# Attention streams with 16 heads of 8 dimensions: full-height products moved behind the second score pairs, normalisation in the third quarter with one reciprocal, output and value projections side by side in one bank

**Profile.** One profiled execution on the slowest core, in us unless ns is written; L12 is line 12 of the kernel. 1 busy time (PEld: TensorE's weight loads), 2 busy tenths in 40 slices (PEclk: granted clock), 3 DMA queues, 4 the chain that ended last, 5 costly groups with the idle time before them and its releaser, 6 DMA issues.

```text
span 2802.2 us, 58934 instructions
## 1 busy us (share of the span) xinstructions
PE 2419.7 (86%) x24102; PEld 1546.8 (55%) x24102; DVE 1731.0 (62%) x4132; ACT 1144.5 (41%) x1655; POOL 914.9 (33%) x1092
## 2 busy tenths in 40 slices
PE   4767898898699769999999999999978775998999
PEld 3734667777355435555555555555545554565776
DVE  3786444442677668788788787887846455673111
ACT  3024222322133225556555655565534322333333
POOL 0235222222566434444444444444411001330000
PEclk8578899998799969999999999999989787998999
DMA  3034212221010000000000000000000001000000
GB/s 124 1 106 165 82 50 82 59 75 52 27 35 27 8 1 2 5 2 4 4 2 5 2 5 2 5 2 5 2 1 1 1 1 61 2 2 1 1 8 8
DMA packets 71528, 71.91 MB, mean 26 GB/s; under 512 B 51040, under 2 KB 64480, under 8 KB 68832
## 3 DMA queue, kind: packets, MB, share of 16 engines
q1 hardware_dynamic: 68944, 66.36, 7.3%
q10 hardware_dynamic: 2320, 1.79, 0.2%
HBM read 43.90 MB, written 24.25 MB: 24 GB/s over the span
## 4 chain that ended last, share of the span: by engine, by line
PE 73%; DVE 11%; issue 6%; POOL 4%; ACT 3%; DMA 1%; POOLq 0%; SPq 0%; DVEq 0%; PEldq 0%; ACTq 0%; another core or an unknown queue 0%
PE turned L472 12%; PE values L450 11%; PE pair L415 6%; PE pair L1450 4%; PE turned L1432 4%; PE misc L540 3%; PE values L795 2%; PE turned L778 2%; PE misc L567 2%; PE turned L478 2%; PE misc L521 2%; PE misc L504 2%; PE pair L431 1%; PE misc L843 1%; ACT PX L580 1%
## 5 line engine op out<-in xcount | busy, mean ns | idle before, releaser
L614 DVE TENSOR_REDUCE negM<-pair 128x2 bf16<-128x512 f32 x1152 | 745.4, 692 | 251.6 <-PE pair L415 197.9
L580 ACT ACTIVATE PX<-turned 128x1024 f32<-128x1024 f32 (+1 forms) x640 | 606.7, 1000 | 480.5 <-PE turned L472 274.1
L472 PE MATMUL turned<-qs,qk 32*128 32x256 f32 (+1 forms) x5120 | 364.9, 399 | 9.8 <-ACT PX L580 3.2
L450 PE MATMUL values<-PX,values_of_heads 128*32 128x256 f32 (+1 forms) x4608 | 360.1, 385 | 0.3 <-ACT PX L580 0.3
L739 POOL TENSOR_TENSOR qk_bf<-mix,head_mask 128x1024 bf16<-128x1024 f32 x80 | 151.6, 1895 | 480.3 <-ACT mix L589 417.8
L472 PEld LDWEIGHTS turned<-qs,qk 32*128 32x128 f32 x5120 | 237.5, 186 | 85.7 <-issue 45.3
L415 PE MATMUL pair<-kf_bf,qk_bf 32*128 32x256 bf16 x2048 | 237.7, 273 | 6.9 <-DVE negM L614 5.4
L415 PEld LDWEIGHTS pair<-kf_bf,qk_bf 32*128 32x128 bf16 x2048 | 108.2, 93 | 154.7 <-issue 78.6
L720 POOL TENSOR_SCALAR qs<-mix,keep 128x256 f32<-128x256 f32 x160 | 148.1, 934 | 99.5 <-PE turned L472 88.2
L722 POOL TENSOR_SCALAR qk<-mix,head_mask,setup_sum 128x256 f32<-128x256 f32 x320 | 173.3, 554 | 0.0
L891 DVE TENSOR_REDUCE negM<-pair 128x2 bf16<-128x512 f32 x128 | 82.8, 692 | 116.5 <-PE pair L765 116.5
(11 more groups left out here) (451 smaller groups left out, 4165.5 us busy)
## 6 DMA issues: line engine op xcount, KB each, us to landing
values_of_heads<-relay_on SPq DMA_DIRECT2D x16, 576.0 KB, 4.6
relay_mixed<-mix SPq DMA_DIRECT2D x8, 640.0 KB, 3.0
PX<-relay_mixed SPq DMA_DIRECT2D x8, 640.0 KB, 4.3
relay_on<-late SPq DMA_DIRECT2D x4, 1152.0 KB, 5.2
relay_on<-mix SPq DMA_DIRECT2D x4, 1152.0 KB, 5.2
relay_v<-V64s SPq DMA_DIRECT2D x4, 1040.0 KB, 5.5
relay_v<-late SPq DMA_DIRECT2D x4, 1040.0 KB, 5.4
V64s<-relay_v SPq DMA_DIRECT2D x4, 1040.0 KB, 7.4
```

The source lines that it names most:

```text
L450: mm = pe.matmul(outs[r], V8[:, v % 2, t, 4 * r + ORDER[k], :], source[:, t * S:(t + 1) * S - q0], start=first, stop=last and not A.gp is ...
L472: mm = pe.matmul(outs[t][r], km[u % 2][strip(r), ORDER[k], t * P:(t + 1) * P], qs[u % 2][strip(r), k // 2, first[t]:S], start=t == 0, stop ...
L580: act.activation(PX[:, slot:slot + 2, 0:cols], ST[half][:, :, 0:cols], ACT.Exp, scale=8 ** -0.5).then_inc(done["ex_exped"], 1)
L614: ins = dve.tensor_reduce(M, PAIR[:, i, :].rearrange("p (t s) -> p t s", t=NT), X_AXIS, ALU.max, negate=True)
```

**Old kernel.**

| what | value |
|---|---|
| time, median of 3 runs | 2784.8 us |
| profiled execution: its own time, its span | 2803.97 us, 2802.2 us |
| busy, whole span | PE 2419.7 us (86%), DVE 1731.0 (62%), ACT 1144.5 (41%), POOL 914.9 (33%) |
| busy, 1200 to 1400 us (expert stream) | PE 191.39 of 200, DVE 159.71, ACT 119.34, POOL 88.63; granted clock 1.00 |
| granted clock, whole span | 0.916 |

**Computes.**

```python
# layer 1, experts: each of the 8 experts is an attention of its own, weighed by a gate per token
def expert_step(acc, params):
    qw, qb_, kw, kb_, vw, vb_, ow, ob_, g = params
    q = (x @ qw.T + qb_).reshape(B, S, H, Dh).transpose(0, 2, 1, 3)      # H = 16, Dh = 8
    k = (x @ kw.T + kb_).reshape(B, S, H, Dh).transpose(0, 2, 1, 3)
    v = (x @ vw.T + vb_).reshape(B, S, H, Dh).transpose(0, 2, 1, 3)
    scores = jnp.einsum('bhqd,bhkd->bhqk', q, k) * scale
    p = jax.nn.softmax(scores, axis=-1)
    o = jnp.einsum('bhqk,bhkd->bhqd', p, v)
    o = o.transpose(0, 2, 1, 3).reshape(B, S, E) @ ow.T + ob_
    return (acc + o * g[..., None], None)
# layer 1, cross attention: the same with an additive mask, and attn * group_prob behind the softmax
# layer 3: the same with rotary q and k, and a causal mask
```

**Modification.** On PE: the projections of q and k (for the rotary stream, of q and its swapped form) move from the end of quarter 1 to the end of quarter 0; the turned outputs, the turned maxima of quarter 2 and the output projection move from between the value halves to behind the second score pair of their quarter; the turning of the normalised outputs moves from the end of quarter 2 to between the value halves of quarter 3. The v projection writes the upper half of `misc` right behind the output projection in the lower half, under one semaphore. On DVE: the reciprocal, in one instruction for both tiles, and the gate, in one, stand at the start of quarter 2, and the two products with them behind the first maxima of that quarter; the turned maxima are taken in quarter 3, and the output and v projections at the start of the next step. On ACT: the bias copies of q and k move to quarter 0, and the copy `onT` stands between the two exponentials of quarter 3. Left out below: renamings, and constructor and gate arguments (the gate is now given for both tiles at once).

```diff
@@ -492,11 +492,39 @@
                     for t in range(NT):
                         mm = pe.transpose(MISC[:, :].bitcast(BF16)[:, t * P:(t + 1) * P], negM[:, 1, t, :], ident_bf[:, :])
                     mm.then_inc(done["ex_max_turned"], 1)
+                if n2 and k == 1 and A.turned:
+                    pe.wait_ge(done["rope_ready"], u + 3)
+                    for a, (weight, data) in enumerate(A.qk(u + 2)[2:4]):
+                        mm = pe.matmul(MISC[:, a * S:(a + 1) * S], weight, data, start=True, stop=True)
+                    mm.then_inc(done["ex_qk_projected"], 1)
+                if ep and k == 3:
+                    pe.wait_ge(done["ex_normed"], u)
+                    if nx:
+                        pe.wait_ge(done["ex_shift_ready"], 2 * u + 3)
+                    for t in range(NT):
+                        mm = pe.transpose(MISC[:, t * P:(t + 1) * P], acc[:, t, :], ident)
+                    mm.then_inc(done["ex_on_turned"], 1)
+                if valued:
+                    value_half(earlier[0], 1, earlier[1])
+                if nx:
+                    score_pair(k, 1)
+                if n2 and k == 0:
+                    if A.gate is not None:
+                        pe.wait_ge(done["expert_loaded"], ((u + 2) // B + 1) * 16)
+                    pe.wait_ge(done["ln_yT"], A.batch(u + 2) // 2 + 1)
+                    if own:
+                        pe.wait_ge(done["ex_shift_ready"], 2 * u + 2)
+                    if some(u + 2):
+                        pe.wait_ge(done["ex_v_taken"], u + 2)
+                    for a, (weight, data) in enumerate(A.qk(u + 2)[0:2]):
+                        mm = pe.matmul(MISC[:, a * S:(a + 1) * S], weight, data, start=True, stop=True)
+                    mm.then_inc(done["ex_q_projected" if A.turned else "ex_qk_projected"], 1)
                 if ep and k == 1:
                     pe.wait_ge(done["ex_o_copied"], 2 * u)
-                    pe.wait_ge(done["ex_shift_ready"], 2 * u + 2 if own else 2 * u)
-                    if A.turned and n2:
-                        pe.wait_ge(done["rope_ready"], u + 3)
+                    if own:
+                        pe.wait_ge(done["ex_shift_ready"], 2 * u + 2)
+                    if n2:
+                        pe.wait_ge(done["ex_qk_taken"], u + 3)
                     if u >= 2:
                         pe.wait_ge(done["ex_added"], u - 1)
                     for t in range(NT):
@@ -507,7 +535,7 @@
                     pe.wait_ge(done["ex_max_taken"], 16 * (u + 1) + 8)
                     if n2:
                         pe.wait_ge(done["ex_qk_taken"], u + 3)
-                    elif ep:
+                    if ep:
                         pe.wait_ge(done["ex_normed"], u)
                     pe.wait_ge(done["ex_v_taken"], u + 2)
                     if own:
@@ -519,53 +547,15 @@
                     pe.wait_ge(done["ex_onT_ready"], u)
                     for t in range(NT):
                         mm = pe.matmul(MISC[:, t * P:(t + 1) * P], onT[:, t * P:(t + 1) * P], A.wo(u - 1), start=True, stop=True)
-                    mm.then_inc(done["ex_projected"], 1)
-                if valued:
-                    value_half(earlier[0], 1, earlier[1])
-                if nx:
-                    score_pair(k, 1)
-                if n2 and k == 1:
-                    if A.gate is not None:
-                        pe.wait_ge(done["expert_loaded"], ((u + 2) // B + 1) * 16)
-                    if ep:
-                        pe.wait_ge(done["ex_normed"], u)
-                    elif own:
-                        pe.wait_ge(done["ex_shift_ready"], 2 * u + 2)
-                    if A.turned:
-                        pe.wait_ge(done["rope_ready"], u + 3)
-                    if some(u + 2):
-                        pe.wait_ge(done["ex_v_taken"], u + 2)
-                    pe.wait_ge(done["ln_yT"], A.batch(u + 2) // 2 + 1)
-                    for a, (weight, data) in enumerate(A.qk(u + 2)[2:4] if A.turned else A.qk(u + 2)):
-                        mm = pe.matmul(MISC[:, a * S:(a + 1) * S], weight, data, start=True, stop=True)
-                    mm.then_inc(done["ex_qk_projected"], 1)
-                if n2 and k == 0 and A.turned:
-                    pe.wait_ge(done["ln_yT"], (u + 2) // 2 + 1)
-                    if own:
-                        pe.wait_ge(done["ex_shift_ready"], 2 * u + 2)
-                    if u >= 2:
-                        pe.wait_ge(done["ex_added"], u - 1)
-                    if u >= -1:
-                        pe.wait_ge(done["ex_v_taken"], u + 2)
-                    for a, (weight, data) in enumerate(A.qk(u + 2)[0:2]):
-                        mm = pe.matmul(MISC[:, a * S:(a + 1) * S], weight, data, start=True, stop=True)
-                    mm.then_inc(done["ex_q_projected"], 1)
-                if ep and k == 2:
-                    pe.wait_ge(done["ex_normed"], u)
-                    if nx:
-                        pe.wait_ge(done["ex_shift_ready"], 2 * u + 3)
-                    for t in range(NT):
-                        mm = pe.transpose(MISC[:, t * P:(t + 1) * P], acc[:, t, :], ident)
-                    mm.then_inc(done["ex_on_turned"], 1)
+                    if not n2:
+                        mm.then_inc(done["ex_projected"], 1)
                 if n2 and k == 3:
-                    if ep:
-                        pe.wait_ge(done["ex_added"], u)
                     if nx:
                         pe.wait_ge(done["ex_shift_ready"], 2 * u + 3)
                     pe.wait_ge(done["ex_qk_taken"], u + 3)
                     for t in range(NT):
-                        mm = pe.matmul(MISC[:, t * D:(t + 1) * D], A.v(u + 2)[1][:, t * P:(t + 1) * P], A.v(u + 2)[0], start=True, stop=True)
-                    mm.then_inc(done["ex_v_projected"], 1)
+                        mm = pe.matmul(MISC[:, S + t * D:S + (t + 1) * D], A.v(u + 2)[1][:, t * P:(t + 1) * P], A.v(u + 2)[0], start=True, stop=True)
+                    mm.then_inc(done["ex_projected" if ep else "ex_v_projected"], 1)
 
         def unit_act(act, A, u):
             ep, own, nx, n2 = A.at(u)
@@ -576,12 +566,15 @@
                         act.wait_ge(done["ex_valued"], 4 * u + k - 1)
                     cols = 2 * S - P if A.turned else 2 * S
                     for half in range(2):
+                        if ep and k == 3 and half == 1:
+                            act.wait_ge(done["ex_on_turned"], u)
+                            act.activation(onT[:, :], MISC[:, 0:S], ACT.Copy).then_inc(done["ex_onT_ready"], 1)
                         slot = k % 2 * 4 + 2 * half
                         act.activation(PX[:, slot:slot + 2, 0:cols], ST[half][:, :, 0:cols], ACT.Exp, scale=8 ** -0.5).then_inc(done["ex_exped"], 1)
                 if ep and k == 0:
                     act.wait_ge(done["ex_valued"], 4 * u)
                     act.activation(OT[:, 1, :], VO[:, S:2 * S], ACT.Copy).then_inc(done["ex_o_copied"], 1)
-                if n2 and k == 1 and not A.turned:
+                if n2 and k == 0 and not A.turned:
                     act.wait_ge(done["ex_qk_projected"], u + 3)
                     if some(u + 2):
                         act.wait_ge(done["ex_masked"], u + 2)
@@ -592,7 +585,7 @@
                     if some(u):
                         act.wait_ge(done["ex_o_turned"], u)
                     act.activation(OT[:, 0, :], VO[:, 0:S], ACT.Copy).then_inc(done["ex_o_copied"], 1)
-                if ep and k == 2:
+                if ep and k == 3 and not own:
                     act.wait_ge(done["ex_on_turned"], u)
                     act.activation(onT[:, :], MISC[:, 0:S], ACT.Copy).then_inc(done["ex_onT_ready"], 1)
 
@@ -620,47 +613,67 @@
                 Q = qs[v % 2][:, half, :]
                 dve.tensor_tensor(Q, Q, MISC[:, :].bitcast(BF16)[:, 0:S], ALU.add).then_inc(done["ex_shift_ready"], 1)
 
+            T = MISC[:, :].rearrange("p (t i h c) -> p t i h c", t=NT, i=2, c=16)
+            r = rden[:, :].rearrange("p (t i h) -> p t i h", t=NT, i=2)
+            steps = A.norm_steps * (u - 1)
+
+            def norm_product(t):
+                o = acc[:, t, :].rearrange("p (h i d) -> p i h d", i=2, d=8)
+                return dve.tensor_tensor(o, T[:, t, :, :, 0:8], r[:, t, :, :].unsqueeze(3).broadcast_to([P, 2, 8, 8]), ALU.mult)
+
+            def add_out(v, w):
+
+                if 0 <= v < A.n:
+                    dve.wait_ge(done["ex_projected"], v + 1)
+                    if v >= 1:
+                        dve.wait_ge(done["ex_added"], v)
+                    dst = A.tokens(v)
+                    dve.tensor_tensor(dst, dst, MISC[:, 0:S].rearrange("p (t d) -> p t d", t=NT), ALU.add).then_inc(done["ex_added"], 1)
+                if 0 <= w < A.n:
+                    if not 0 <= v < A.n:
+                        dve.wait_ge(done["ex_v_projected"], w + 1)
+                    if some(w):
+                        dve.wait_ge(done["ex_v_placed"], w)
```

(84 more changed lines are left out.)

**After the run.** Run time went down by 0.63%.

The changed kernel takes 2780.68 us (median of 20 runs, 2767.32 to 2798.88), the kernel before in the same comparison 2794.87 us (20 runs, 2780.61 to 2817.61). The ratio is 0.9937, with a 95% interval of 0.9914 to 0.9959: 0.4 to 0.9% faster, 11 to 24 us. The forecast was 2760 us with a range of 2730 to 2792.

A forecast was written before the change was run, and what follows sets the result against it. Waiting on PE, 1.36 us per expert step, about 87 us over 64, was taken as all the change can win. A gain of 0.33 us x 64 = 21 us, plus perhaps 4 us from 16 other steps, gave 2760 us, between 2730 and 2792.

The forecast's parts named there:

- the 16 steps outside the expert stream: Steps of the other streams, not laid out in the forecast: they may give 4 us.
- no product gets cheaper: Expert step on PE: products need 14.65 us, none goes away, so only 1.36 us of waiting can be won.
- waiting falls from 1.36 to 1.03 us: Expert step on PE: waits of 0.16, 0.34, 0.46 and 0.07 us by quarter, a step of 15.7 us.
- the strongest way to the other side: New waits in quarters 1 and 2 come to 0.3 us more than laid out; steps 16.3 us, time near 2803 us.
- the turn through the score pairs' banks: PE is held by `pair`: next group 2.17 us after first pair, halves and pairs fill 1.78; a product between hides this.
- the gap ahead of the q and k projections: Expert step on PE: the 0.54 us gap goes, as these projections no longer wait for the normalisation.
- merging the two reciprocals: On DVE: two reciprocals and a gate product are lost, off the path.

**Why the prediction was right in its time, and wrong in most of its steps.**

The time fell inside the forecast range (2780.68 us for 2730 to 2792), and on the forecast side. The forecast gain was 25 us; the medians differ by 14 us, and the interval of the ratio is 11 to 24 us. The forecast also counted from 2784.8 us, a median of 3 runs, and the kernel before took 2794.87 us over 20 runs, so half of the 21 us by which its middle value missed lies in the starting point. **The main cause of the outcome** is a sum of three: the masked stream won 22.3 us, the 64 expert steps won 12.8 us, and the rotary stream lost 19.7 us, together 15.4 us won. In the profiles a stretch at the low clock between the first two takes 6.6 us back, but no run shows that the change causes it.

**Wrong: that the 16 steps outside the expert stream may give 4 us.** This was the step that failed worst. It held neither sign nor size of either stream; that their sum, 22.3 - 19.7 = 2.6 us, comes near 4 is luck. In the rotary stream the k projection lies in the shared bank `misc` until VectorE has turned it by the angle, which it does behind the maxima of the quarter. The old order put the turned outputs, which need the same bank, ahead of the k projection; the new order puts them right behind it, and TensorE stood 2.35 to 2.46 us in each of five steps. A step at the full clock took 21.5 us instead of 18.9. Behind three of the five holes the clock fell as well (16 matmuls in up to 1.67 us instead of 0.94), and steps of 22 to 25 us came of it. With this one quarter alone as it had been, and all else of the change kept, the stream took 139.8 us instead of 158.8, against 139.1 in the kernel before: nearly the whole loss lay there. In the masked stream the step fell from 29.47 to 26.23 us. Half of that is the order on VectorE. A shift of 0.41 us used to stand behind a weighting of 2.81 us, and TensorE waited 1.53 us for it; with nothing but that order turned round in the kernel before, the step took 27.75 us. The other half, 1.5 us, was not taken apart by a run. Both streams share the edited code, but not the work around it, and each of them, with 8 steps, moved more time than the 64 steps of the expert stream.

**Wrong: that no product gets cheaper, so that waiting is all the change can win.** The forecast took the distance of each group of matmuls from the old trace as its price. Those prices held a cost that depends on the neighbour. Two value halves side by side take 1.00 us and not 2 x 0.57; the output and v projections side by side 1.09 us and not 2 x 0.64. The groups of an expert step, where nothing holds them, fell from 14.65 to 14.18 us, while its waiting rose, so it is not less waiting that won the expert stream. With one score pair put back between the two projections, both took 0.64 us again and the step went from 15.75 to 15.94 us. The Trainium skill, "TensorEngine Tiling (Array Packing)", section "Key Properties", states that changing the tiling mode drains TensorE. The 0.19 us agree with it: in the trace the score pairs work on 32 rows, the value products on 32 columns and the projections on the whole array. No run kept the mode apart from what else changes between these groups, their type and their bank.

**Wrong: that waiting falls from 1.36 to 1.03 us in an expert step.** It rose to 1.57, 0.54 us more than laid out. By quarter the forecast had 0.16, 0.34, 0.46 and 0.07 us; it was 0.35, 0.45, 0.73 and 0.04. The forecast held that the group behind a second score pair starts no sooner than 2.17 us after the first pair, 0.38 us of it between the end of the first pair's maxima and that start. In quarter 0 of the kernel before, the rows that it read have 0.54 us there, and 2.33 us in all (1500.97 to 1503.30 us), so a wait of 0.33 us stood in that quarter already; in the changed kernel it is 2.35 us. In quarter 2 it is 2.38 us: the turned maxima started 0.21 us after the normalisation, whose products stand behind two maxima in VectorE's queue. In quarter 1 it is 2.09 us, less than forecast, but the value halves there fill 0.14 us less, and what was saved in them came back as waiting. So of the 0.47 us of cheaper products only the 0.19 us of quarter 3 are shown to shorten the step, and they are most of the 0.26 us that it won. The step of 15.75 us, against a forecast of 15.7, is right by luck, by two errors that cancel: 0.47 us of product time not foreseen, 0.54 us of waiting too little.

**Wrong in its sum: the strongest way to the other side.** It assumed 0.3 us more waiting than laid out and made of it a step of 16.3 us and 2803 us in all. But 15.7 + 0.3 is 16.0 us, the step of the kernel before; 16.3 us needs 0.6 us more. The waiting did grow by 0.54 us over the layout, nearly that, and only the cheaper products kept the step at 15.75.

**Half right: what holds TensorE is the turn through the score pairs' banks.** It is, but the forecast held that a full-height product between the value halves hides it. With the turned outputs put back between the halves of quarter 1, that quarter fell from 3.64 to 3.30 us and the next rose from 3.55 to 3.93; the step stayed at 15.79. Over quarters 1 and 2 TensorE's pairs and their maxima on VectorE wait for each other in turn, and room made in one place is waited away at the next pair.

**Right: the gap ahead of the q and k projections goes.** It was 0.54 us, and no gap stands there now in a usual step. In exchange these products, which now come a quarter earlier, wait for the load of a new expert's weights at each change of expert: 2.1 us in all between 1100 and 2000 us, and none in the kernel before.

**Right by the trace: merging the two reciprocals is off the path.** Behind the reciprocal and the gate VectorE stood idle for 0.60 us until the next score pair was there; no run kept them apart. The forecast counted two reciprocals less; it is one less, since one instruction stands where two did. It also saves nearly nothing: one over 32 columns took 0.35 us, two over 16 took 0.37 together.

**What to carry to other kernels.**

When streams share a piece of code, lay out a step of each before pricing an edit; here the few steps not laid out moved more time than the many that were, once for better and once for worse. Ask first what moves in each of them: a condition in the code can let another product through than in the stream next to it. Ask of every product that is moved who holds its output bank at its new place. And take the price of a group of matmuls with its neighbours: here the same group cost less beside one of its own shape, so order can save product time with no wait involved, while a wait in a chain of single banks can just move to the next link.

**What the runs showed of the hardware.**

On TensorE the neighbour of a group changes its price. With a group of the same shape beside it instead of another shape between, two full-height products saved 2 x 0.64 - 1.09 = 0.19 us, two value halves 2 x 0.57 - 1.00 = 0.14 us.

The clock does not answer to the length of one hole alone. In the rotary stream of the changed kernel five holes of 2.35 to 2.46 us stand ahead of the turned outputs. The first was followed by 16 matmuls in 0.94 us, the full clock of 2.4 GHz, and so was the last, of 2.46 us; the hole of the same length at 2449.78 us was followed by the same matmuls in 1.67 us, and the granted clock from 2440 to 2460 us was 0.74, a mean of both levels. PE at the last one:

```profile
2474.95 0.63 PE L532 MATMUL misc<-C,OT 128*128 128x128 f32 x4 [2.46 <-DVE mix L692]
2475.50 0.94 PE L472 MATMUL turned<-qs,qk 32*128 32x256 f32 x16
```

The router between the masked and the expert stream shows the other side, how late the clock comes back, in code that was not changed and with the same hole ahead. PE before, then after:

```profile
984.33 4.07 PE L1162 MATMUL turned<-C,mix 128*128 128x128 f32 x16 [10.26 <-DVE mix L1774]
988.23 3.69 PE L1292 MATMUL pair<-W,on 128*128 128x64 f32 x32
```

```profile
951.67 4.10 PE L1167 MATMUL turned<-C,mix 128*128 128x128 f32 x16 [10.26 <-DVE mix L1779]
955.56 6.93 PE L1297 MATMUL pair<-W,on 128*128 128x64 f32 x32
```

The same 32 matmuls took 3.24 us longer, at a granted clock of 0.50 (1.2 GHz) instead of 1.00, and 32 others behind them 7.00 us instead of 4.00. The stretch was 74.1 us in the profile of the kernel before and 80.4 to 80.9 us in all five others. One of those is the kernel before with a single VectorE operation moved, so the new order on TensorE is not needed for it; what sets the moment at which the clock comes back stays open.

VectorE's weighting of two heads took 1.29 us in one quarter and 2.81 in another of the same step, where GpSimd ran its own share of it (2.94 us) at the same time. VectorE before, the shorter one:

```profile
774.07 1.29 DVE L653 TENSOR_TENSOR mix<-PX,V64s 128x512 f32<-128x512 f32 x2
```

The Trainium skill, "SBUF — State Buffer", section "SBUF: two separate sides", states that a VectorE operation with two operands in SBUF and a GpSimd operation that reads SBUF shut each other out for whole instructions; the two durations agree with that, but no run here kept the engines apart.
